# Weight sums on one engine over two groups, silu left in PSUM, and a changed order of loads and products

### What is the reference?

```python
x = x + attn(layernorm(x))          # top-32 attention, 2048 tokens x 1024 per core
x = x + ffn(layernorm(x))

def ffn(x):                         # HIDDEN 1024, INNER 4096
    gate = silu(bitlinear(x, w_gate))
    up = bitlinear(x, w_up)
    return bitlinear(gate * up, w_down)

def bitlinear(x, w):                # act_quant: rows to integers -128..127 times a scale
    return act_quant(x) @ weight_quant(w).T   # weight_quant: w to -1, 0, 1 times a scale
```

### What does the change do?

All 32 weight sums are on GpSimd. They are spread over groups 1 and 2 by the list `SUM_AT` of (group, block), each of blocks 0 to 5 of the list in two halves, and a refill of a buffer waits for the sums of its block alone. `down_sum` waits for the last `h_out` of group 2 and the last `gu_sums` of group 3. In groups 3 and 4 silu writes back into its PSUM bank, so the banks X and Y are free when VectorE has multiplied, and the product into V stands second in the period instead of fourth. Both loads of `x2l` are issued together after the outputs' stores. On ScalarE a few passes over the down weights change places with silus.

```diff
@@ -29,6 +29,8 @@
 WSUM = {"t1": 0, "t2": 1, "t3": 2, "t4": 3}
 WUNIT = {"t1": 0, "t2": 1, "t3": 2, "t4": 3, "b22": 4, "b11": 5, "b21": 6}
 N_RING = 6
+
+SUM_AT = [(0, 1), (0, 3), (0, 5), (1, 0), (1, 2), (1, 4), (1, 6), (1, 7)]
 
 
 PASSES = [("A", i) for i in range(32)] + [("B", k) for k in range(32)]
...
-            def t_sum(oc, kind):
-
-                i, k = oc % 2, 4 * oc + WSUM[kind]
-                e.wait_ge(d_gt[i], 16 * (4 + oc // 2 + 1))
-                e.wait_ge(d_ut[i], 16 * (4 + oc // 2 + 1))
+            def t_sum(pos, kind, halves=2):
+
+                g, oc = SUM_AT[pos]
+                n = 8 * g + oc
+                i, k = n % 2, 4 * pos + WSUM[kind]
+                e.wait_ge(d_gt[i], 16 * (n // 2 + 1))
+                e.wait_ge(d_ut[i], 16 * (n // 2 + 1))
                 if k >= N_RING:
                     e.wait_ge(d_ts[k % N_RING], 16 * (k // N_RING))
+                    e.wait_ge(g_wt, k - 3)
                 else:
                     e.wait_ge(p_t, PST["p", 14, 1] + 1)
-                b11, b12, b22 = gt[i][:, 0:2048], ut[i][:, 0:2048], ut[i][:, 2048:4096]
+                b11, b21 = gt[i][:, 0:2048], gt[i][:, 2048:4096]
+                b12, b22 = ut[i][:, 0:2048], ut[i][:, 2048:4096]
+                t1, t2 = (unit(8 + (4 * pos + WSUM[t]) % N_RING) for t in ("t1", "t2"))
                 if kind == "t1":
                     x, y = b12, b11
+                elif kind == "t2":
+                    e.wait_ge(g_wt, 4 * pos + 1)
+                    x, y = b22, t1
+                elif kind == "t3":
+                    x, y = b22, b12
                 else:
-                    e.wait_ge(g_wt, 2 * oc + 1)
-                    x, y = b22, unit(8 + (k - 1) % N_RING)
-                e.tensor_tensor(out=unit(8 + k % N_RING), in0=x, in1=y, op=ALU.subtract,
-                                saturate=False).then_inc(g_wt, 1)
+                    e.wait_ge(g_wt, 4 * pos + 2)
+                    x, y = b21, t2
+                for j in range(halves):
+                    a, z = 2048 // halves * j, 2048 // halves * (j + 1)
+                    op = e.tensor_tensor(out=unit(8 + k % N_RING)[:, a:z], in0=x[:, a:z],
+                                         in1=y[:, a:z], op=ALU.subtract, saturate=False)
+                op.then_inc(g_wt, 1)
 
...
             rstd_2(4)
             stage_load(66)
-            for i in range(5, 11):
-                rstd_2(i)
+            rstd_2(5)
+            rstd_2(6)
+            for kind in WSUM:
+                t_sum(0, kind)
+            rstd_2(7)
+            t_sum(1, "t1")
...
+            t_sum(2, "t4")
+            rstd_2(14)
...
             for i in range(32, 36):
                 clip(i)
-            t_sum(0, "t1")
-            clip(36)
-            t_sum(0, "t2")
...
+            for kind in WSUM:
+                t_sum(3, kind)
+            for i in range(36, 39):
+                clip(i)
+            t_sum(4, "t1")
+            t_sum(4, "t2")
             clip(39)
+            t_sum(4, "t3")
+            t_sum(4, "t4")
+            for i in range(40, 43):
+                clip(i)
+            t_sum(5, "t1")
             clip(43)
+            t_sum(5, "t2")
+            t_sum(5, "t3")
             clip(44)
+            t_sum(5, "t4")
+            for i in range(45, 48):
+                clip(i)
+            for pos in (6, 7):
+                for kind in WSUM:
+                    t_sum(pos, kind, 1)
+            e.wait_ge(v_kq, 16)
+            e.wait_ge(v_gs, 8)
             for kind in ("t1", "t2", "t4", "t3"):
                 for i in range(4):
                     down_sum(kind, i)
...
@@ -662,14 +689,11 @@
                     e.dma_start_transpose(out=k_fm[cc][:, b:b + 8, :], in_=h_rounded(cc, hf)[:, a, :]
                                           ).then_inc(d_kt[2 * cc + hf], 16)
 
-            def t_store(oc):
-                i = oc % 2
+            def t_store(pos):
+                oc = SUM_AT[pos][1]
                 for kind in ("t1", "t2", "t3", "t4"):
-                    k = 4 * oc + WSUM[kind]
-                    if kind in ("t1", "t2"):
-                        e.wait_ge(g_wt, 2 * oc + 1 + WSUM[kind])
-                    else:
-                        e.wait_ge(v_wt, 2 * oc + 1 + WSUM[kind] - 2)
+                    k = 4 * pos + WSUM[kind]
+                    e.wait_ge(g_wt, k + 1)
                     e.dma_start(out=scr_w[oc][:, 2048 * WSUM[kind]:2048 * WSUM[kind] + 2048],
                                 in_=unit(8 + k % N_RING)).then_inc(d_ts[k % N_RING], 16)
 
@@ -768,9 +792,9 @@
                     e.wait_ge(p_u, 4 * (n - 1))
                 else:
                     e.wait_ge(v_msk, NT - 1 + n)
-                if n >= 10:
-                    e.wait_ge(g_wt, 2 * (n - 10) + 2)
-                    e.wait_ge(v_wt, 2 * (n - 10) + 2)
+                before = ((n - 2) // 8, (n - 2) % 8)
+                if n >= 2 and before in SUM_AT:
+                    e.wait_ge(g_wt, 4 * SUM_AT.index(before) + 4)
                 if n < 8:
                     for j in range(4):
                         e.wait_ge(d_f8[j], 16 * (n + 1))
@@ -828,25 +852,35 @@
             x2_store(15)
             xd_load(8)
             xd_load(9)
+            t_store(0)
             gu_load(3)
             for i in range(10, 13):
                 xd_load(i)
             gu_load(4)
             xd_load(13)
             xd_load(14)
+            t_store(1)
             gu_load(5)
             xd_load(15)
-            for i in range(6, 10):
+            gu_load(6)
+            t_store(2)
+            for i in range(7, 10):
                 gu_load(i)
-            for oc in range(8):
-                t_store(oc)
-                if oc < 6:
-                    gu_load(10 + oc)
-                if oc == 5:
-                    x2_load(0)
-                    x2_load(1)
-                    for i in range(4):
-                        dt_load(i)
+            t_store(3)
+            gu_load(10)
+            gu_load(11)
+            t_store(4)
+            gu_load(12)
+            gu_load(13)
+            t_store(5)
+            gu_load(14)
+            gu_load(15)
+            x2_load(0)
+            x2_load(1)
+            t_store(6)
+            for i in range(4):
+                dt_load(i)
+            t_store(7)
             for w in range(2):
                 for part in "bacd":
                     w_load(w, part)
@@ -873,15 +907,13 @@
                     c = 4 + 2 * n
                     p = 2 * (n % 2)
                     k_trans(g, p, 0)
-                    if n >= 1:
-                        x2_load(c + 1)
                     k_trans(g, p + 1, 0)
                     k_trans(g, p, 1)
                     y_store(c)
                     k_trans(g, p + 1, 1)
                     y_store(c + 1)
                     x2_load(c + 2)
-            x2_load(13)
+                    x2_load(c + 3)
             y_store(12)
             y_store(13)
             x2_load(14)
@@ -1166,7 +1198,7 @@
 
                 g, oc, q, c0, c1 = where(B)
                 if oc >= 1:
-                    e.wait_ge(a_sx, B - 1)
+                    e.wait_ge(v_hw, 2 * (B - 2) + 1)
                 elif g == 2:
                     e.wait_ge(v_y, 1 + 2 * q)
                 else:
@@ -1246,7 +1278,7 @@
                 if n == 0:
                     e.wait_ge(g_wd, 16)
                 if n < 4:
-                    e.wait_ge(a_sx, last_block(n) + 1)
+                    e.wait_ge(v_hw, 2 * last_block(n) + 1)
                 else:
                     e.wait_ge(v_yp, 6 * (n - 2) + 6)
                 product("X", q, a_block(4 * g + 2 * q, 0), block(0, 0), True)
@@ -1518,9 +1550,9 @@
                 b2(first)
                 for B in range(first + 1, first + 16):
                     b1(B)
+                    b5(B)
                     b3(B - 1)
                     b7(B - 1)
-                    b5(B)
                     b6(B)
                     b2(B)
                     b4(B - 1)
@@ -1731,7 +1763,7 @@
                 g, oc, q, c0, c1 = where(B)
                 e.wait_ge(p_w1562, 4 * B + 1)
                 if oc >= 1:
-                    e.wait_ge(a_sy, B - 1)
+                    e.wait_ge(v_hw, 2 * (B - 2) + 2)
                 elif g == 3:
                     e.wait_ge(v_yp, 6 * q + 6)
                 e.activation(out=bank("Y", q), in_=bank("X", q), func=AF.Copy, bias=0.0, scale=1.0
@@ -1763,22 +1795,14 @@
                 g, oc, q, c0, c1 = where(B)
                 e.wait_ge(p_w1562, 4 * B + 4)
                 e.wait_ge(v_scl, 2 * (g + 1))
-                if B >= 1:
-                    e.wait_ge(v_hw, 2 * B - 1)
-                else:
-                    e.wait_ge(v_h, 64)
-                e.activation(out=sg[0][:], in_=bank("X", q), func=AF.Silu, bias=0.0,
+                e.activation(out=bank("X", q), in_=bank("X", q), func=AF.Silu, bias=0.0,
                              scale=sclg[:, c0:c0 + 1]).then_inc(a_sx, 1)
 
             def silu_y(B):
 
```

(108 more changed lines are left out.)

### What does the profiler show before the change?

How to read it: one execution, slowest core, us unless ns; L and a number is a source line. 1 busy time by engine, 2 the same in 40 slices (tenths; PEclk the granted TensorE clock), 3 DMA queues, 4 the chain that set the end, 5 groups by cost and what they waited for, 6 DMA issues and landing times.

```text
span 1174.9 us, 17619 instructions; the slowest of 8 cores (1157.4 to 1174.9 us)
## 1 busy us (share of the span) xinstructions
PE 1078.0 (92%) x5564; PEld 505.6 (43%) x5608; DVE 806.8 (69%) x1049; ACT 634.1 (54%) x671; POOL 348.8 (30%) x279
## 2 busy tenths in 40 slices
PE   5897999999999999989996897993999999999898
PEld 2553444444444445434443443441444444444343
DVE  3649918899659988368687765599566765666552
ACT  1376899767476779557784452320455524555200
POOL 0450111555544300012383768598000000000000
PEclk9898999999999999999998998996899999999899
DMA  9999888777987987788635897565745386441652
GB/s 281 323 220 284 254 274 267 237 266 232 296 268 253 291 272 259 255 274 280 187 122 174 252 267 218 173 166 141 222 146 169 99 176 183 145 125 33 148 126 108
DMA packets 114186, 248.66 MB, mean 212 GB/s; under 512 B 57648, under 2 KB 57648, under 8 KB 101808
## 3 DMA queue, kind: packets, MB, share of 16 engines
q1 hardware_dynamic: 93648, 130.05, 37.6%
q0 software_dynamic: 13968, 82.89, 23.1%
q10 hardware_dynamic: 6480, 34.61, 9.6%
HBM read 201.41 MB, written 37.75 MB: 204 GB/s over the span
## 4 chain that ended last, share of the span: by engine, by line
PE 54%; DMA 15%; DVE 11%; issue 9%; POOL 4%; SPq 3%; ACT 3%; DVEq 0%; ACTq 0%; POOLq 0%
PE psA L1151 8%; PE psC L1151 8%; PE psC L1087 5%; PE psA L1107 5%; PE psA L1014 5%; PE psA L1232 4%; PE psC L1232 4%; PE psA L1119 4%; DVE h L2453 3%; DMA wt<-scr_tu 3%; DMA xd<-scr_x 3%; PE psA L987 3%; PE psA L1025 2%; PE psA L1051 2%; DMA stg<-wg_r 2%
## 5 line engine op out<-in xcount | busy, mean ns | idle before, releaser
L1107 PE MATMUL psA<-wt,qx 128*128 128x512 fp8e4 x512 | 125.4, 389 | 20.4 <-DMA wt<-scr_tu 20.4
L1119 PE MATMUL psA<-wt,qx 128*128 128x512 fp8e4 x512 | 123.8, 386 | 4.6 <-DVE h L2423 4.6
L1014 PE MATMUL psA<-xn_fm,qx 128*128 128x512 bf16 x501 | 114.5, 385 | 12.9 <-ACT S_sb L1627 8.2
L413 POOL TENSOR_SCALAR stg<-stg,wm,wnm 128x2048 f32<-128x2048 f32 x48 | 104.4, 2176 | 72.5 <-DMA stg<-wd_r 43.3
L1634 ACT ACTIVATE stg<-stg 128x2048 f32<-128x2048 f32 x48 | 91.5, 1907 | 14.9 <-DMA stg<-wg_r 12.5
L1720 ACT ACTIVATE sg<-psA,sclg 128x512 f32<-128x512 f32 x64 | 43.7, 684 | 87.6 <-PE psA L1107 86.3
L2423 DVE SCALAR_TENSOR_TENSOR h<-psA,sclu,sg 128x512 f32<-128x512 f32 x64 | 47.7, 746 | 56.5 <-PE psA L1119 44.6
L1107 PEld LDWEIGHTS psA<-wt,qx 128*128 128x128 bf16 x512 | 50.0, 100 | 80.6 <-issue 26.5
L1014 PEld LDWEIGHTS psA<-xn_fm,qx 128*128 128x128 bf16 x512 | 50.0, 99 | 72.6 <-issue 16.2
L1119 PEld LDWEIGHTS psA<-wt,qx 128*128 128x128 bf16 x512 | 50.6, 99 | 67.1 <-issue 10.5
L1725 ACT ACTIVATE h<-h,m32c,qs 128x2048 f32<-128x2048 f32 x32 | 64.9, 2084 | 18.9 <-DVE qinvh L2436 16.0
(11 more groups left out here) (209 smaller groups left out, 2063.2 us busy)
## 6 DMA issues: line engine op xcount, KB each, us to landing
stg<-wg_r POOLq DMA_DIRECT2D x32, 1024.0 KB, 8.4
stg<-wu_r POOLq DMA_DIRECT2D x32, 1024.0 KB, 7.5
stg<-wd_r ACTq DMA_DIRECT2D x29, 1024.0 KB, 8.1
wt<-scr_tg SPq DMA_DIRECT2D x32, 512.0 KB, 6.1
wt<-scr_w SPq DMA_DIRECT2D x32, 512.0 KB, 4.2
xs<-x SPq DMA_DIRECT2D x16, 512.0 KB, 17.1
x2r<-x SPq DMA_DIRECT2D x16, 512.0 KB, 6.7
scr_x<-x2r SPq DMA_DIRECT2D x16, 512.0 KB, 6.4
```

The lines of the kernel that those rows point to most:

```text
L413: e.tensor_scalar(out=stg[n % 3][:], in0=stg[n % 3][:], scalar1=wm[:, w:w + 1], scalar2=wnm[:, w:w + 1], op0=ALU.min, op1=ALU.max).then_in ...
L1014: mm = e.matmul(ps[:, kk * 512:(kk + 1) * 512], qx[:, t, jc, :], xn_fm[:, jc, ks:ks + 512], start=(jc == 0), stop=(jc == NE - 1))
L1107: mm = e.matmul(psA[cc % 2][:, 0:512], qx[:, c, ic, :], gt[i][:, ic * 512:(ic + 1) * 512], start=(ic == 0), stop=(ic == NE - 1))
L1119: mm = e.matmul(psA[cc % 2][:, 512:1024], qx[:, c, ic, :], ut[i][:, ic * 512:(ic + 1) * 512], start=(ic == 0), stop=(ic == NE - 1))
```

### What were the times without the change?

| what | value |
|---|---|
| median of 3 runs | 1172.42 us (1170.86 to 1172.78) |
| the profiled execution's own time | 1176.46 us |
| its span, slowest core | 1174.9 us |
| TensorE busy with matmuls | 1078.0 us (92%) |
| VectorE busy | 806.8 us (69%) |
| ScalarE busy | 634.1 us (54%) |
| GpSimd busy | 348.8 us (30%) |
| DMA moved | 248.66 MB, mean 212 GB/s |
| `t_sum` on GpSimd (L437) | 16 of mean 4307 ns |
| `t_sum` on VectorE (L2474) | 16 of mean 3130 ns |

### Did it help?

The kernel now needs 1.2% less time.

The changed kernel took 1170.17 us in the median of 4 runs (1157.0 to 1183.07). The ratio to the kernel before is 0.9876 (95% interval 0.9848 to 0.9905). Of 1172.4 us that is 14.5 us less, a change clear of the noise and smaller than 2%. The forecast was 1133 us, 39 us less, in a range of 1119 to 1153.

What follows compares the result with a forecast made beforehand. TensorE was taken to bound the kernel, apart from gaps that other engines and the DMA cause. Gains 14 + 21.6 + 4.5 + 7 = 47 us, costs 8: 1172.4 - 47 + 8 = 1133 us, range 1119 to 1153.

Steps and rivals of the forecast that it cites:

- group 2's waits for weight blocks: Group 2: TensorE loses 20.4 us in three waits for a refilled block; sums on GpSimd release most buffers in time, gaining 14 us.
- holding the down sums back: Between groups 2 and 3: TensorE's waits of 13.7 and 7.9 us for VectorE, slowed by GpSimd's down sums, go; gain 21.6 us.
- the x2 loads: Before group 4's down products: of TensorE's 5.0 us, where VectorE waited for a late x2 load, 4.5 us go.
- the clock would give 7 us: After each of some five long TensorE gaps the low clock costs 1.5 us more; closing them gains 7 us.
- 8 us would cover the costs: Costs of 8 us: GpSimd's sums stretch VectorE's layernorm in group 1; bank X waits for VectorE's multiply in groups 3 and 4.
- silu in PSUM could only cost: Groups 3 and 4: TensorE has no gap, 187 matmuls filling 40 us, so silu in PSUM can only cost there.
- The strongest way to the other side: Six refills each 5 us late, VectorE missing its period by 1 us 30 times in groups 3 and 4: about 1185 us.

### Why was the forecast right in direction and wrong in size?

The main cause of the outcome: the change closes gaps after group 1 worth 48.2 us (group 2 18.2 us shorter, groups 3 and 4 27.1 us, the last down products 5.9 us, less 3.0 us that the plain down product grew), but the weight sums that it moves into group 1 make that group 28.8 us longer, 149.9 to 178.7 us. With T3 and T4 on VectorE again and all sums in group 2, group 1 took 147.3 us and the kernel 0.9746 of the time before instead of 0.9876, in 1145.11 us.

TensorE's two new waits come from the order of GpSimd's program. Its three small layernorm operations per tile (1.4 us, `rstd_2`) stand behind weight sums whose block is not loaded yet; GpSimd waited 17.27 and 14.69 us, ScalarE behind it 15.21 and 13.19 us, TensorE behind that twice 12.1 us, and its mean granted clock was 0.84 and 0.79 in those windows, 1.00 before. With the same sums on GpSimd but the small steps put between them, the two kinds of wait fell from 24.2 to 7.7 us, group 1 took 169.3 us, and the kernel 0.9754 of the time before, in 1147.01 us. So this much of the order is shown to cost 9.4 us of that stage and 14 us of the kernel's time; one more small step stayed behind the sums. Moving the sums brought nothing even then: groups 1 and 2 together took 299.6 us, with the old sums 301.2, in the kernel before 299.3. All that the change gained net comes from what it does after group 2.

- **That group 2's waits for weight blocks would give 14 of their 20.4 us.** Right: they fell to 6.8 us, by 13.6. Group 2 became 18.2 us shorter, as the clock came back too for most of it (in the two windows from 640 to 720 us its mean was 0.90 and 0.87, now 1.00). But group 1 paid for it.
- **That holding the down sums back would give 21.6 us between groups 2 and 3.** Right, with its mechanism: both waits are gone. Groups 3 and 4 became 27.1 us shorter; the addition of 4.04 us takes 0.42. With the hold alone taken out the additions took 4.04 us again, TensorE waited 11.7 us, and groups 3 and 4 grew by 14.5 us. The down sums ended at 851.7 us, 54 us before the first down product of group 3 (some 50 were forecast). That the hold alone is worth less than 21.6 us may be because the weight sums no longer load VectorE, which was not tried.
- **That the x2 loads would give 4.5 us.** The size is right: the wait of 5.0 us is 1.0, and the last stage is 5.9 us shorter with the clock. VectorE's wait of 4.3 us there for an x2 load is gone, as forecast. The new order of loads was not taken back alone, and with silu in SBUF, under the same order, waits of 4.4 us for x2 loads were there again.
- **That the clock would give 7 us.** Half right: it came back behind the closed gaps (27.1 us for 21.6 us of waits), and was lost again behind the new ones in group 1.
- **That 8 us would cover the costs, since GpSimd's new sums would stretch VectorE's layernorm work.** This is the step that failed. Stretching was there and small: the rounding into `xq`, 0.68 us, took 1.96 us beside a sum. What cost was waiting: I had asked what a sum beside VectorE does and not what stands behind a sum in GpSimd's own program. The diff shows it, `rstd_2(8)` after `t_sum(1, "t1")`, and that sum needs block 3, which is refilled when TensorE is done with block 1. The term was 28.8 us for group 1 instead of about 8, and these 21 us are most of the 24 by which the forecast of 1133 us missed.
- **That silu in PSUM could only cost.** Wrong, though the sum had no term for it. TensorE had no gap in the periods, but the down sums now ran beside the first of them. With silu in SBUF most of the multiplies took 2.70 to 2.92 us there instead of 0.75, TensorE waited 6.2 us, groups 3 and 4 took 260.1 us instead of 249.4, and the kernel 1.0024 of the time before. Without the hold the kernel took 1172.14 us, without silu in PSUM 1172.11 us or more, so each is worth some 15 us where the other is there. The Trainium skill, SBUF — State Buffer, section Who interferes with whom, says that a VectorE operation with two SBUF inputs contends with a GpSimd operation that reads SBUF, and one with a single SBUF input outside the two-port modes does not. The traces agree: beside the down sums two SBUF inputs took 2.92 us, one from SBUF and one from PSUM 0.74 us.
- **The strongest way to the other side** (refills 5 us late and VectorE missing its period by 1 us, 1185 us) did not happen: refills cost 6.8 us in all and groups 3 and 4 stayed full.

What is left with the small steps between the sums: group 1 is still 19.4 us longer than before. Set beside the kernel before, product by product, TensorE is 3.3 us behind at 553.9 us. It loses 7.6 us more around its wait of 5.98 us for block 5, and 8.5 us around the one of 6.20 us for a silu, behind the one small step that still stood behind four sums; the matmuls after each wait were slow at first, eight in 3.35 and 3.57 us instead of 1.89. Block 5 was late because its load waits for the last sum of block 3 (issued at 542.24 us instead of 536.76) and because it took longer to land (16.7 us instead of 10.8). Whether the added stores slow the landing was not tried, and so stays open.

### What carries over to other kernels?

Before long work is moved onto a lightly loaded engine, list the short operations that stay in that engine's program and who waits for them: 1.4 us of work behind a sum that waits for its data cost TensorE 12 us, twice. Long work should be placed where its inputs are surely there, and cut so that a short step waits for one piece at most. Work that is held back to keep it from one neighbour runs beside the next one: ask what that one reads, and from where.

### What did the runs show of the hardware that I had not expected?

A VectorE multiply of 128x512 f32 beside GpSimd's fp8 sums depends on where its second tensor lies: mostly 2.70 to 2.92 us with both in SBUF, 0.74 to 0.75 us with one in PSUM, and 0.75 us with both in SBUF once GpSimd is idle (the median of the same line). The maximum over 128x1024 f32, one SBUF input, stays at 1.22 us beside them. And a gap on TensorE cost more beyond its length than the 1.5 us reckoned with: after the 12.10 us wait eight matmuls took 3.57 us and the next eight, after 0.67 us more of waiting, 2.49, where eight take 1.89 in the rows around them.
